# Attention kernel: the transpose of the maxima one slot earlier, their split on GpSimd

## The diff under test

The transpose with the maxima goes from slot 2 (behind the second pair of scores) to slot 1, behind weigh. The split into two parts goes from VectorE, where it stood behind the last maximum of a job, to GpSimd, where it opens the next step; the minus sign goes into the constant of the keys' extra columns. GpSimd's window is applied pair by pair, in slots 1 and 3, in four operations for a job and no longer in two for all four heads in slot 3. The wait for the copy stands one matmul later, behind the first matmul of the queries' scores.

```diff
-TURN_SLOT = 2
+TURN_SLOT = 1
 # GpSimd
+            def split_maxima(job):
+                pool.wait_ge(dve_bank_read, DVE_USE[("scores", job, HG - 1)] + 1)
+                n, g = divmod(job, G)
+                heads = stack(q_tok[n % 3])[:, :, HG * g:HG * (g + 1), :]
+                pool.tensor_copy(heads[:, :, :, HR], maxima[:, job % 2]).then_inc(maxima_high_done, 1)
+                pool.wait_ge(maxima_high_done, job + 1)
+                pool.tensor_tensor(heads[:, :, :, HR + 1], maxima[:, job % 2], heads[:, :, :, HR].bitcast(F32),
+                                   ALU.subtract).then_inc(maxima_low_done, 1)
-            def window(job, kb):
-                if kb == 0:
-                    pool.wait_ge(act_bank_read, ACT_USE[("scores", job, HG - 1)] + 1)
-                sign = 1 if kb == 0 else -1
-                p = probs[:, job % 2, :, kb, P:2 * P] if kb == 0 else probs[:, job % 2, :, kb, 0:P]
-                pool.affine_select(out=p, in_=p, compare_op=ALU.is_ge, fill=0.0, base=0,
-                                   pattern=[[0, HG], [-sign, P]], channel_multiplier=sign).then_inc(window_done, 1)
+            def window(job, pair):
+                pool.wait_ge(act_bank_read, ACT_USE[("scores", job, pair[1])] + 1)
+                first = key_major_head(pair[0])
+                for kb in range(TT):
+                    sign = 1 if kb == 0 else -1
+                    p = probs[:, job % 2, first:first + 2, kb, (1 - kb) * P:(2 - kb) * P]
+                    pool.affine_select(out=p, in_=p, compare_op=ALU.is_ge, fill=0.0, base=0,
+                                       pattern=[[0, 2], [-sign, P]], channel_multiplier=sign)\
+                        .then_inc(window_done, 1)
-            pads(k_tok[0], 1.0)
+            pads(k_tok[0], -1.0)
...
             for s in range(LAST_STEP):
+                if 0 <= s - 1 < JOBS:
+                    split_maxima(s - 1)
                 for slot in range(4):
...
-                    if slot == 3 and 0 <= s - 2 < JOBS and SEQ[(s - 2) // G][0] == 0:
-                        for kb in range(TT):
-                            window(s - 2, kb)
+                    if slot % 2 == 1 and 0 <= s - 2 < JOBS and SEQ[(s - 2) // G][0] == 0:
+                        window(s - 2, PAIRS[slot // 2])
 # VectorE
             def maximum(job, j):
+                if j == 0 and job >= 2:
+                    dve.wait_ge(maxima_low_done, job - 1)
...
-            def minus_maxima(job):
-                dve.wait_ge(dve_bank_read, DVE_USE[("scores", job, 3)] + 1)
-                n, g = divmod(job, G)
-                heads = stack(q_tok[n % 3])[:, :, HG * g:HG * (g + 1), :]
-                dve.tensor_scalar(heads[:, :, :, HR], maxima[:, job % 2], -1.0, None, ALU.mult)\
-                    .then_inc(maxima_high_done, 1)
-                dve.wait_ge(maxima_high_done, job + 1)
-                dve.scalar_tensor_tensor(out=heads[:, :, :, HR + 1], in0=maxima[:, job % 2], scalar=-1.0,
-                                         in1=heads[:, :, :, HR].bitcast(F32), op0=ALU.mult, op1=ALU.subtract)\
-                    .then_inc(maxima_low_done, 1)
...
-                        if slot == 2:
-                            minus_maxima(s)
 # TensorE, scores
-                if 0 <= key < JOBS and pair[0] == 0:
-                    pe.wait_ge(act_bank_read, ACT_USE[("maxima", key)] + 1)
                 for j in pair:
                     for half in range(TT):
                         if query < JOBS:
                             query_major(query, j, half)
+                        if 0 <= key < JOBS and j == 0 and half == 0:
+                            pe.wait_ge(act_bank_read, ACT_USE[("maxima", key)] + 1)
                         if 0 <= key < JOBS:
                             key_major(key, j, half)
 # TensorE, weigh
-                    pe.wait_ge(window_done, 2 * (FIRST_JOBS.index(job) + 1))
+                    pe.wait_ge(window_done, 4 * (FIRST_JOBS.index(job) + 1))
 # TensorE, the loop
+                    if slot == WEIGH_SLOT and 0 <= s - 3 < JOBS:
+                        weigh(s - 3)
                     if slot == TURN_SLOT and 0 <= s - 1 < JOBS:
                         turn_maxima(s - 1)
-                    if slot == WEIGH_SLOT and 0 <= s - 3 < JOBS:
-                        weigh(s - 3)
```

More of the change, by code:

```diff
@@ L468, in _ @@
             norm_scale(0, 0)
-            pads(k_tok[1], 1.0)
+            pads(k_tok[1], -1.0)
             pads(q_tok[1], 0.0)
```

## The computation

```python
def attention(q, k, v, scale, window):          # 16 heads of 8
    scores = einsum('bhqd,bhkd->bhqk', q, k) * scale
    if window: scores = where(abs(iq - ik) <= 128, scores, -big)
    return einsum('bhqk,bhkd->bhqd', softmax(scores), v)

x = x + attention(layernorm(x), ctx, ctx, 1, window=True)
s = layernorm(x)
a = attention(s @ Wq + bq, s @ Wk + bk, s @ Wv + bv, 8 ** -0.5, window=False)
t = layernorm(s + a @ Wo + bo) * g1 + be1
e = remainder(floor(t @ router_w + router_b), 4)
y = t + (relu(t @ W1[e] + b1[e]) @ W2[e] + b2[e])
out = x + layernorm(y) * g2 + be2
```

## Baseline

| | |
|---|---|
| median of 3 runs | 260.65 us (259.76 to 264.13) |
| the profiled execution's own time, its span | 262.91 us, 261.2 us |
| TensorE matmul (PE) busy | 214.7 us (82%) |
| VectorE (DVE) busy | 167.9 us (64%) |
| ScalarE (ACT) busy | 149.6 us (57%) |
| GpSimd (POOL) busy | 56.2 us (22%) |
| TensorE's granted clock, mean | 0.857 of full speed |

### Its profile

The page is one execution under the profiler, slowest core; times in us unless marked ns, Lnnn a source line. Parts: engine busy times, 40 slices in busy tenths (PEclk is TensorE's granted clock), DMA queues, the critical chain, the costliest instruction groups (busy, mean ns, idle before and its releaser), DMA issues.

```text
span 261.2 us, 4969 instructions
## 1 busy us (share of the span) xinstructions
PE 214.7 (82%) x1865; PEld 146.0 (56%) x1865; DVE 167.9 (64%) x471; ACT 149.6 (57%) x334; POOL 56.2 (22%) x94
## 2 busy tenths in 40 slices
PE   1688768788779688879887988788789999999991
PEld 1454344424454354435454655576557777999991
DVE  6578578888496759485689385554977335554414
ACT  4645577626793567386456555876655565445350
POOL 6412323334352403335121030200101010110101
PEclk9999799968795759595566599999977999999997
DMA  4386000000000000000000000000000000000000
GB/s 121 69 236 192 0 0 4 0 4 0 3 0 0 3 0 1 3 0 3 1 0 3 0 0 3 0 4 0 3 0 3 21 3 0 3 20 0 23 0 20
DMA packets 6395, 4.85 MB, mean 19 GB/s; under 512 B 594, under 2 KB 5346, under 8 KB 6372
## 3 DMA queue, kind: packets, MB, share of 16 engines
q1 hardware_dynamic: 5828, 4.27, 5.9%
q10 hardware_dynamic: 544, 0.26, 0.3%
HBM read 4.01 MB, written 0.52 MB: 17 GB/s over the span
## 4 chain that ended last, share of the span: by engine, by line
PE 57%; ACT 16%; DVE 10%; issue 8%; DMA 3%; SPq 3%; POOL 1%; POOLq 0%; DVEq 0%; ACTq 0%
PE HEADS L964 15%; ACT probs L783 11%; PE dve_bank L900 10%; PE Y L1028 8%; DVE maxima L567 4%; PE act_bank L1001 4%; DMA xb<-in_x 3%; PE dve_bank L987 3%; PE act_bank L880 3%; PE act_bank L1002 2%; PE act_bank L1003 2%; ACT q_max_rows L775 2%; PE act_bank L924 2%; PE HEADS L1028 2%; PE Y L1022 1%
## 5 line engine op out<-in xcount | busy, mean ns | idle before, releaser
L783 ACT ACTIVATE probs<-act_bank 128x512 f32<-128x512 f32 x128 | 69.6, 596 | 60.2 <-PE act_bank L924 60.0
L567 DVE TENSOR_REDUCE maxima<-dve_bank 128x2 f32<-128x512 f32 x104 | 67.8, 685 | 44.3 <-PE dve_bank L900 25.7
L900 PE MATMUL dve_bank<-k_rows,q_rows 24*128 24x256 f32 x208 | 39.5, 378 | 20.1 <-ACT q_max_rows L775 19.8
L900 PEld LDWEIGHTS dve_bank<-k_rows,q_rows 24*128 24x128 f32 x208 | 24.6, 222 | 41.2 <-ACT q_max_rows L775 25.0
L964 PE MATMUL HEADS<-probs,values 128*32 128x256 f32 x512 | 45.9, 490 | 2.0 <-POOL probs L444 1.3
L802 ACT ACTIVATE hid<-act_bank,b_cols 128x256 f32<-128x256 f32 x64 | 26.9, 473 | 23.1 <-PE act_bank L1003 22.8
L924 PE MATMUL act_bank<-q_max_rows,k_rows 26*128 26x256 f32 x256 | 39.4, 375 | 0.0
L422 POOL TENSOR_TENSOR rstd<-var_eps,half 128x2 f32<-128x2 f32 x16 | 11.4, 711 | 125.2 <-DVE var_eps L514 125.1
L444 POOL TENSOR_SCALAR_AFFINE_SELECT probs<-probs 128x512 f32<-128x512 f32 x32 | 19.7, 639 | 41.3 <-ACT probs L783 41.3
L1028 PE MATMUL Y<-w,hid 128*128 128x128 f32 x192 | 28.1, 293 | 0.0
L964 PEld LDWEIGHTS HEADS<-probs,values 128*32 128x32 f32 x512 | 16.4, 131 | 17.0 <-issue 10.4
(11 more groups left out here) (110 smaller groups left out, 339.9 us busy)
## 6 DMA issues: line engine op xcount, KB each, us to landing
w<-in_L_ffn_W SPq DMA_DIRECT2D x1, 1024.0 KB
cb<-in_ctx SPq DMA_DIRECT2D x4, 128.0 KB, 5.9
out<-x SPq DMA_DIRECT2D x4, 128.0 KB, 1.9
xb<-in_x ACTq DMA_DIRECT2D x2, 128.0 KB, 3.2
xb<-in_x SPq DMA_DIRECT2D x2, 128.0 KB, 8.7
g_b<-in_L_ffn_ln_g SPq DMA_DIRECT2D x2, 64.0 KB, 6.7
be_b<-in_L_ffn_ln_b SPq DMA_DIRECT2D x2, 64.0 KB, 6.9
wqkv<-in_L_ffn_Wq SPq DMA_DIRECT2D x1, 64.0 KB, 2.9
```

Of the source, the lines that this page charges most:

```text
L567: dve.tensor_reduce(maxima[:, job % 2, :, j], tile[:].rearrange("p (t k) -> p t k", k=S), AX.X, ALU.max)\
L783: act.activation(probs[:, job % 2, key_major_head(j), :, :], tile[:].rearrange("p (k q) -> p k q", q=S), ACT.Exp, scale=SCALE2 if SEQ[job ...
L900: ins = pe.matmul(tile[:, qt * S:(qt + 1) * S], q_rows[n % 2][rows, g, qt * P:(qt + 1) * P], k_rows[n % 3][rows, g, :], start=SEQ[n][0] == ...
```

## Expected

TensorE was taken to bound the kernel, its largest wait being for ScalarE's copy. Gains of 1.5 + 7 + 1.5 less 1.5 us for the split made 8.5 us, so 252.2 us, range 246 to 259.5.

## On the chip

Run time went down by 6.2%.

The changed kernel takes 245.01 us in the median (242.60 to 250.86), the kernel before beside it 260.68 us. The ratio is 0.938 with a 95% interval of 0.928 to 0.948: 15.7 us less, 6%.

What follows compares the result with a forecast made beforehand.

Steps and rivals of the forecast that it cites:

- the move on which the forecast rested: Transpose runs behind weigh, half a step earlier, the copy between the two pairs of exponentials; scores wait of 19.8 us nearly vanishes.
- The step that failed: On TensorE, all other work stays, so the time changes by its idle time alone; largest wait, for ScalarE's copy, 19.8 us.
- For the first attention 1.5 us were forecast: First attention: a new wait of weigh takes over part of the removed scores wait, leaving a gain of 1.5 us.
- weigh left waiting some 0.75 us in a step: First attention: exponentials and one pair's windows need 1.7 us; scores and mostly a stack cover them, about 0.75 us idle left.
- For the steps between 1.5 us were forecast: Steps between first attention and the experts' part: perhaps 1.5 us of gain.
- From 140 us on, beside the experts, 7 us were forecast: Second attention: no windows, experts' matmuls cover the exponentials; 7.7 us of waits go almost whole, counted as 7 us.
- The wait for the copy vanished as forecast: TensorE's scores: their wait for ScalarE's copy of the turned query rows, 19.8 us, should nearly vanish.
- GpSimd's split was not late: GpSimd's split, bounded by 1.22 us, mostly fits under weigh; where VectorE lags, the transpose waits, 1.5 us back.
- the case that late splits and weigh's waits eat the gain, at 259 us: GpSimd delivers every split late behind its windows, weigh also waits; stays at 259 us; within 2%: 0.35, slower: 0.08.

## Looking back

### Why the prediction was wrong

The prediction said 252.2 us, from 246 to 259.5; measured were 245.0 us. The direction was right, but by luck: the move on which the forecast rested gave nothing. The size fell out of the range, and the reason given for it was not the cause.

**The main cause.** The gain comes from the split on GpSimd and the windows by pair. These two alone, with the transpose and the wait for the copy left as they were, took 245.4 us, a ratio of 0.944 (0.939 to 0.950), while TensorE still waited 20.1 us for the copy. The split alone gave 0.977 (0.967 to 0.986), the windows added the rest. The transpose in its new place, with the wait one matmul later, gave 1.001 (0.995 to 1.008) by itself, and putting the transpose back in the changed kernel cost nothing (243.9 us).

**The step that failed** is the first: that all of TensorE's other work stays, so that the time moves with its wait for ScalarE's copy, 19.8 us. A wait was taken for a price. The wait did go, but TensorE's work then filled nearly as much more time, most of it in the scores. The kernel with split and windows alone and the changed kernel differ only in the place of the transpose and of the wait. From the one to the other TensorE's idle time fell from 43.0 to 29.3 us and its busy time rose from 200.4 to 213.2 us, at the same mean clock (0.938 and 0.939) and in the same time (245.4 and 245.0 us). The scores, 512 matmuls in both, fill 39.4 us with the wait and 49.7 us without it (L900 and L924 together). The place of the wait did most of that: with the transpose alone put back in the changed kernel, the wait was 12.3 us and the scores filled 48.1 us. By line (busy us, mean ns), with the wait:

```profile
L900 PE MATMUL dve_bank<-k_rows,q_rows 24*128 24x256 f32 x208 | 36.8, 360 | 20.2 <-ACT q_max_rows L775 19.2 <-DVE res L620 0.9
L924 PE MATMUL act_bank<-q_max_rows,k_rows 26*128 26x256 f32 x256 | 35.9, 354 | 0.0
```

and in the changed kernel:

```profile
L924 PE MATMUL act_bank<-q_max_rows,k_rows 26*128 26x256 f32 x256 | 44.4, 357 | 2.0 <-ACT probs L783 1.8
L900 PE MATMUL dve_bank<-k_rows,q_rows 24*128 24x256 f32 x208 | 43.3, 367 | 1.9 <-DVE maxima L581 1.2 <-ACT q_rows L772 0.7
```

One matmul takes hardly longer, so they overlap less. Behind the wait, eight of them ran within 0.5 us (86.00 to 86.51 us in the kernel before); started as soon as they could, eight spread over 2.1 us in one step of the changed kernel (82.57 to 84.65 us, the clock falling to half within it), one of them waiting for the exponentials:

```profile
83.86 0.57 PE L924 MATMUL act_bank<-q_max_rows,k_rows 26*128 26x256 f32 x1 [0.50 <-ACT probs L783]
```

In the first attention a second path stood close behind as well. From a pair's exponentials to weigh run the copy, the scores and a stack, and beside them GpSimd's windows, 1.22 us. In one step of the kernel before both ended within 0.1 us of each other; with the transpose moved alone, weigh stood waiting for the windows 0.73 us in one step, though only 2.7 us over the span. The view of waits had shown 1.3 us for the windows, because a wait is booked only for what comes last.

**VectorE's split had no term in the sum.** That VectorE is rid of the split stands nowhere in it. But in one step the split stood ahead of a projection's bias add: 2.36 us from the start of the maxima to the add before, 1.20 us after. It was also longer than its work. Free of GpSimd, each of its two operations took about 0.17 us. Of the last 31 splits, 12 had both operations end within 0.04 us of one of GpSimd's two window operations; 11 of these first ones and all 12 second ones took 0.52 to 0.55 us. Five more first operations and one more second one ended so with another operation of GpSimd, and took 0.29 to 0.69 us. VectorE and GpSimd before (start, us, ...):

```profile
123.50 0.53 DVE L576 TENSOR_SCALAR q_tok<-maxima 128x8 fp32r<-128x8 f32 x1
124.07 0.55 DVE L579 SCALAR_TENSOR_TENSOR q_tok<-maxima,q_tok 128x8 fp32r<-128x8 f32 x1
```

```profile
123.37 1.23 POOL L444 TENSOR_SCALAR_AFFINE_SELECT probs<-probs 128x512 f32<-128x512 f32 x2 [1.47 <-ACT probs L783]
```

The windows, 0.64 us each in this pair, end at 124.01 and 124.60; the splits end at 124.03 and 124.62. The Trainium skill, "SBUF — State Buffer", section "Who interferes with whom", says that VectorE and GpSimd share a port pair under an exclusive lock, for which VectorE contends in a mode that uses both of its pairs, or with two inputs in SBUF while GpSimd reads SBUF. The trace agrees for these operations (0.17 us free, 0.53 to 0.55 us beside these windows). On GpSimd the two operations took 0.20 and 0.22 us in the mean. How much of the split's 2.3% comes from the stretching and how much from its place, no run tells apart.

**The clock had no term either.** TensorE was granted half speed for some 75 of 261 us before and some 30 of 242 us after. Filling a part of the pause with 120 extra matmuls, with nothing removed, took the kernel before to 247.6 us (0.955, 0.942 to 0.968) at a clock of 0.963. So half speed costs time in this kernel. How much of the change's gain goes this way is open. From the kernel before to the one with split and windows alone, TensorE's idle time fell only from 46.5 to 43.0 us; its busy time fell from 214.7 to 200.4 us for the same 1865 matmuls, at a clock of 0.857 and 0.938. With the extra matmuls in both kernels, split and windows still gave 11.6 us (247.6 to 235.9 us) where they gave 15.3 us without; as the clock was higher there too, up to 7 of these 11.6 us can be clock, by an estimate from the granted clocks (0.953 and 0.982) and from weigh, which took 1.94 us at half speed for 1.07 us; at least some 4 us are not.

**The places of the gain were the wrong way round.** For the first attention 1.5 us were forecast, with weigh left waiting some 0.75 us in a step; jobs 0 to 11, which all belong to it, gave 8.5 us, and weigh's waits were 1.8 us over the whole span. For the steps between 1.5 us were forecast, and jobs 12 to 19 gave 7.2 us. From 140 us on, beside the experts, 7 us were forecast; jobs 20 to 30 gave 2.1 us. There the wait for the copy did go, 6.7 us before and none after, and TensorE's idle time fell by 5.0 us, but its busy time rose by 2.9 us for the same 614 matmuls at nearly the same clock (0.93, 0.95). The scores are what got longer (busy us, mean ns), before:

```profile
L924 PE MATMUL act_bank<-q_max_rows,k_rows 26*128 26x256 f32 x84 | 11.7, 336 | 0.0
L900 PE MATMUL dve_bank<-k_rows,q_rows 24*128 24x256 f32 x68 | 9.7, 334 | 7.0 <-ACT q_max_rows L775 6.7 <-DVE att L588 0.3
```

and after:

```profile
L924 PE MATMUL act_bank<-q_max_rows,k_rows 26*128 26x256 f32 x84 | 13.6, 325 | 0.3 <-ACT probs L783 0.3
...
L900 PE MATMUL dve_bank<-k_rows,q_rows 24*128 24x256 f32 x68 | 12.4, 329 | 1.4 <-DVE maxima L581 1.2 <-ACT q_rows L772 0.2
```

Together they fill 14.9 us where they filled 11.8 us, without a longer mean, so here too they overlap less. A part of it is the one matmul that now runs ahead of the wait and of the others: with the transpose put back in the changed kernel the scores filled 13.9 us here. A likely reason for the rest is that they now meet ScalarE's exponentials, which still hold the banks; no run took that by itself.

**What held:** The wait for the copy vanished as forecast, GpSimd's split was not late (the transpose waited 0.7 us for it in all, 1.5 us were allowed), and the case that late splits and weigh's waits eat the gain, at 259 us, did not come.

**Left open:** the windows by pair without the split were not tried, nor what each of the two parts gives at a clock held up. By which way each of them acts, shorter steps or clock, is not settled.

### What to carry to other kernels

The time that an engine waits for something is not what it gains when that thing comes earlier: before counting it, ask whether the work behind the wait only spreads out into it, and look for the next path that ends just behind. Count the small operations on a busy engine by what stands behind them, and look whether they are stretched beside a neighbour's. Where a matmul engine pauses in every step, see its granted clock too: here filling a part of the pauses with work gave a ratio of 0.955, while taking the wait away did nothing for clock or time.

### What the runs showed of the hardware

TensorE's clock fell to half although it was 82% busy over the span and, from 20 us on, no single wait was longer than 1.8 us; with four matmuls more in each step the mean was 0.963 in place of 0.857. The Trainium skill, "TensorE: Matmul & The Clock Gate", section "A second HAM failure mode: psum-queue depth-cycling", tells of a kernel whose short idle times between groups of matmuls made the clock swing between its two levels. The trace of the kernel before agrees: pauses of about 0.9 us (19.8 us in 22 waits) went with a clock that swung between 0.5 and 1. These pauses alone do not set it: with the split and the windows by pair, 20.1 us of the same waits went with a mean clock of 0.938.

GpSimd's window costs little less for half the work: 0.64 us for 128x512 and 0.41 us for 128x256, so that GpSimd spends 24.6 us on all windows where it spent 19.7 us; the smaller ones can end 0.45 us earlier behind the last exponentials (0.77 us for a pair against 1.22 us for all four heads).
